# A four-layer graph network on one core: the last bias of each layer added by DMAs in DRAM instead of by GpSimd in SBUF

## The chip, the core and the metric

The kernel runs on one core of a Trainium2 chip. A core has TensorE (PE), VectorE (DVE), ScalarE (ACT), GpSimd (POOL) and SyncE (SP), each with an instruction queue of its own, and 16 DMA engines that move data between DRAM and SBUF, or within DRAM. DMAs are issued here from SyncE's queue and from GpSimd's. The metric is the device time of one execution in microseconds (us), less being better.

## What is computed

Four graph layers run one after the other on 1250 nodes of 768 features, over 20000 edges and one self loop per node. Each adds its input to its result and normalises:

```python
edge_index = jnp.stack([src, dst])
x = _layernorm(x + _L0_gnn_ref(x, edge_index, ...), axis=-1)   # GAT, 4 heads, elu, GAT
x = _layernorm(x + _L1_gnn_ref(x, edge_index, L1_gnn_W, L1_gnn_b), axis=-1)   # GCN
x = _layernorm(x + _L2_gnn_ref(x, edge_index, ...), axis=-1)   # GAT, relu, GAT
x = _layernorm(x + _L3_gnn_ref(x, ..., edge_index), axis=-1)   # GCN, relu, GCN
```

`_layernorm` subtracts the mean and divides by the deviation. Every `_Ln_gnn_ref` ends in a sum over edges to which a bias of 768 numbers is added, the same for all nodes:

```python
out = jax.ops.segment_sum(msg, dst, num_segments=n)
return out + b
```

The layer's residual sum is thus x + out + b, with b being `L0_b2`, `L1_b`, `L2_b2` and `L3_b2` in the kernel.

## The kernel before

The 1250 nodes are T = 10 blocks of P = 125. The edges become a dense matrix of counts (how many edges go from one node to another) that stays in DRAM, in `counts_dram`; a sum over edges is then a matrix product with tiles of it, in which a GAT layer first weighs each count by an exponential.

The opening, called graph, builds the counts block by block. VectorE writes one-hot rows into five slots (L1107, L1108) and TensorE multiplies them into PSUM (L1535). ScalarE copies a block out as `ct` (L823), GpSimd adds the diagonal for the self loops (L691) and writes a mask `m_out` (L695), VectorE sums degrees (`deg`, L1113), TensorE transposes the block (L1544) and ScalarE writes the transposed counts as `c_out` (L811). SyncE stores `m_out` (L541) and `c_out` (L543) into DRAM. Both are single buffers: GpSimd writes the next `m_out`, and ScalarE the next `c_out`, when the store before has landed. TensorE begins block b when `c_out` of block b - 2 is written, since both use the same PSUM banks:

```python
if later:
    hold(pe, c_ready, b - 1 + 1)
```

Ahead of that loop SyncE issues loads of the edges, of attention vectors (`a1_row`), of 4 MB of weights (`w1_rows`) and of four blocks of x. GpSimd issues ten fills of `heads_dram` with zeros (L684) and two fills of blocks of `y_dram` (L686), then starts its part of the loop. These fills only give the semaphores of the stores their first counts.

The last aggregation of each layer is the stage called along. It goes over the nodes in NC2 = 5 chunks of two blocks. In a chunk the counts come in ten tiles `c_in`, in a ring of five (L620); of each tile a high part `p_hi` (ScalarE) and a low part `p_lo` (VectorE, L1352) are made, in GAT layers after the exponential and the multiplication with the count (L1345), and TensorE multiplies them with the node features (L1826). After tile 8 of a chunk TensorE also transposes the finished blocks of the chunk before (L1575). Layers 0 and 2 end in a GAT stage, layers 1 and 3 in a GCN stage.

For the two blocks of a chunk SyncE loads the residual (x or `y_dram` of the layer before) into `ev`, behind tile 8 of the same chunk in its queue (L650). GpSimd adds the bias to it, out of `bias_row`, which SyncE loads at the start of each stage (L644, L768). VectorE then adds the scaled product to the residual (L1463), takes statistics (L1469, L1471) and normalises (L1479), and GpSimd stores the two blocks to `y_dram` or `out` (L774). Each step waits on semaphores; the order on each engine is that in which the program is written, where the work on chunk c - 1 stands among the tiles of chunk c.

Of the kernel before, what the change touches and what calls it, by code (L numbers as in the profile page):

```python
# [27 lines left out]
ALU = mybir.AluOpType  # L28
ACT = mybir.ActivationFunctionType
AX = mybir.AxisListType  # L30
ds = bass.ds

N, D, E = 1250, 768, 20000
HEADS, HID = 4, 512
P = 125
# [47 lines left out]
def build(nc, x, src, dst, L0_W1, L0_a1s, L0_a1d, L0_b1, L0_W2, L0_a2s, L0_a2d, L0_b2, L1_W, L1_b,  # L83
# [3 lines left out]
    masks_dram = nc.dram_tensor("masks_dram", (T, P, N), BF16, kind="Internal").ap()  # L87
    heads_dram = nc.dram_tensor("heads_dram", (T, P, D), F32, kind="Internal").ap()
    y_dram = [nc.dram_tensor(f"y{n}_dram", (T, P, D), F32, kind="Internal").ap() for n in range(3)]
    x_blocks = x.rearrange("(t p) f -> t p f", p=P)  # L90
    out_blocks = out.rearrange("(t p) f -> t p f", p=P)

    with ExitStack() as ctx:
        place = [0]

        def at(name, shape, dt, offset=None):

            size = mybir.dt.size(dt)
            for n in shape[1:]:
                size *= n  # L100
            if offset is None:
                offset = place[0]
                place[0] += (size + 31) // 32 * 32
            return nc.alloc_sbuf_tensor_at(name, shape, dt, offset=offset)
# [4 lines left out]
        def sem(name):  # L109
            return ctx.enter_context(nc.semaphore(name))  # L110
# [20 lines left out]
        ws = at("ws", [128, 2, D], F32)  # L131
        ev = at("ev", [128, 4, D], F32)
        bias_at = place[0]
        bias_row = at("bias_row", [P, D], F32)
        a_at = place[0]
        a_row = at("a_row", [128, 2, D], F32)
        ident = at("ident", [128, 128], F32)
# [127 lines left out]
        ev_scaled, ev_act, ev_exp, ev_done = sem("ev_scaled"), sem("ev_act"), sem("ev_exp"), sem("ev_done")  # L265
        b_in = sem("b_in")

        agg2_mm, agg2_read, res_in, res_ready = sem("agg2_mm"), sem("agg2_read"), [sem(f"res_in{i}") for i in range(2)], sem("res_ready")
        bias_in, var_ready, std_ready, ln_step = sem("bias_in"), sem("var_ready"), sem("std_ready"), sem("ln_step")
        stored = [sem(f"stored{i}") for i in range(2)]  # L270


# [246 lines left out]
        def _(sp):  # L519
# [115 lines left out]
            def along(n, kind, layer, following, eps):  # L635
                hold(sp, ev_done, n["f1"] + 2)
                sp.wait_ge(fold_low, T + 2)
                if layer:
                    for r in range(2):
                        hold(sp, stored[r], 16 * n["c2"] + 16)  # L640
                res = x_blocks if layer == 0 else y_dram[layer - 1]
                hold(sp, res_ready, 2 * n["c2"])
                last_bias = (L0_b2, L1_b, L2_b2, L3_b2)[layer]
                sp.dma_start(bias_row[:], last_bias.rearrange("(a f) -> a f", a=1).broadcast_to([P, D])  # L644
                             ).then_inc(bias_in, 16)

                def residual(c):
                    for r in range(2):
                        hold(sp, agg2_read, 2 * n["c2"] + 2 * c + 1)
                        sp.dma_start(ev[:P, 2 + r, :], res[ds(2 * c + r, 1)].rearrange("t p f -> (t p) f")  # L650
                                     ).then_inc(res_in[r], 16)

                residual(0)
                counts(n, 0, 0, BW, 0, hook_weights(n, following))
                with sp.Fori(1, NC2) as c:
                    counts(n, c, 1, BW, c * BW, lambda s: residual(c) if s == 8 else None)
# [7 lines left out]
        def _(pool):  # L664
# [4 lines left out]
            def graph():  # L669
# [12 lines left out]
                pool.wait_ge(graph_const, 2)  # L682
                for t in range(T):
                    pool.dma_start(heads_dram[t], zeros[:]).then_inc(sum_added[t % 2], 16)  # L684
                for r in range(2):
                    pool.dma_start(y_dram[0][r], zeros[:]).then_inc(stored[r], 16)  # L686

                def block(b, r, _):
                    hold(pool, ct_out, b + 1)
# [71 lines left out]
            def along(n, kind, layer, following, eps):  # L761
                dest = out_blocks if layer == 3 else y_dram[layer]

                def residual(c):
                    for r in range(2):
                        pool.wait_ge(bias_in, 16 * (layer + 1))
                        pool.wait_ge(res_in[r], 16 * (n["c2"] + c + 1))
                        nc.gpsimd.tensor_tensor(ev[:P, 2 + r, :], ev[:P, 2 + r, :], bias_row[:],  # L768
                                                ALU.add).then_inc(res_ready, 1)

                def store(c):
                    for r in range(2):
                        pool.wait_ge(y_ready, 2 * (n["c2"] + c) + r + 1 + 1)
                        pool.dma_start(dest[ds(2 * c + r, 1)].rearrange("t p f -> (t p) f"), ev[:P, r, :]  # L774
                                       ).then_inc(stored[r], 16)

                residual(0)
                for s in range(T):
                    hook_weights(n, following, s)
                with pool.Fori(1, NC2) as c:  # L780
                    store(c - 1)
                    residual(c)
                store(NC2 - 1)
                if layer == 3:
                    for r in range(2):
                        pool.wait_ge(stored[r], 16 * (n["c2"] + NC2) + 16)
# [265 lines left out]
        def _(dve):  # L1052
# [387 lines left out]
            def along(n, kind, layer, following, eps):  # L1440
# [3 lines left out]
                def statistics(c, bank):  # L1444
                    link = chain_from(ln_step, n["ln"] + c * ln_links(kind, eps))
                    dve.wait_ge(y_ready, 2 * (n["c2"] + c) + 1)
                    for r in range(2):
# [8 lines left out]
                            by = rden[:, r, 1:2]  # L1456
                        else:
                            by = dinv[:, ds(2 * c + r, 1)]
                        dve.wait_ge(res_ready, b + 1)
                        dve.wait_ge(stored[r], 16 * (n["c2"] + c) + 16)  # L1460
                        dve.wait_ge(y_turned, n["y"] + (2 if layer == 3 else 2 * c + r + 1))
                        y = ev[:P, r, :]
# [432 lines left out]
```

## Time and profile before

| | |
|---|---|
| time, median of 3 runs | 2312.23 us (2305.11 to 2313.48) |
| profiled execution | span 2302.2 us from the first to the last instruction; its own time lies among the runs above, 2.9 to 11.3 us over the span |
| TensorE busy | 81% |
| VectorE busy | 63% |
| ScalarE busy | 32% |
| GpSimd busy | 22% |
| DMA | 69 GB/s over the span |

The profile is of one execution. Its page gives busy times, a picture in 40 slices, DMA queues and the costliest groups; the trace behind it answers what an engine did in a stretch and what ended its waits. q1 is the queue of the DMAs that SyncE issues, q0 of those that GpSimd issues. The share of a queue is the time that its packets took, out of the time of all 16 engines in the stretch.

### The profile page before, as it was taken

To read this page: it belongs to the slowest core of one execution; us is meant where nothing else is said; L and a number is where in the kernel's file an instruction comes from. 1 tells how busy PE (TensorE), PEld (TensorE's weight loads), DVE (VectorE), ACT (ScalarE), POOL (GpSimd) and SP (SyncE) were. 2 spreads that over 40 slices of the span, in tenths; PEclk is the share of its full clock that TensorE was granted. 3 is DMA by queue.
4 is the path that set the end of the run, shared out by engine and by line. 5 is a ranking of instruction groups with operands and counts; after the bars stand their busy time and mean duration, and the time that the engine had idled before them with its cause. 6 is when DMAs were issued, how large, how long until landed. Compare 5 with 4: busy or idle time off the path is not lost. (4 is left out here: it accounts for less than half of the span.)

```text
span 2302.2 us, 32863 instructions
## 1 busy us (share of the span) xinstructions
PE 1870.2 (81%) x9334; PEld 1686.4 (73%) x9334; DVE 1457.6 (63%) x2554; ACT 740.0 (32%) x1394; POOL 516.2 (22%) x387
## 2 busy tenths in 40 slices
PE   6775777877886788778928888999789988899995
PEld 4553466866786678767928888869687988899985
DVE  8998459754975596569557745644862477433344
ACT  0112234423442343235324432222431244333221
POOL 3221104221422141224143111210520021010012
PEclk9987798989898989888969999999899999999998
DMA  6113221241134113311433231322100222211023
GB/s 233 35 33 77 77 70 49 66 100 42 44 77 83 49 38 79 79 54 37 102 111 92 78 95 32 113 67 77 50 24 11 83 77 78 66 35 39 26 73 97
DMA packets 107104, 158.15 MB, mean 69 GB/s; under 512 B 46553, under 2 KB 69213, under 8 KB 105985
## 3 DMA queue, kind: packets, MB, share of 16 engines
q1 hardware_dynamic: 96801, 119.59, 16.9%
q0 software_dynamic: 10208, 37.43, 7.7%
q8 instruction: 42, 0.69, 0.1%
q14 instruction: 53, 0.43, 0.1%
HBM read 115.42 MB, written 41.58 MB: 68 GB/s over the span
## 5 line engine op out<-in xcount | busy, mean ns | idle before, releaser
L1763 PE MATMUL ps<-p_hi,h_hi 125*128 125x418 f32 x840 | 305.6, 392 | 134.3 <-DVE p_lo L1352 49.6
L1708 PE MATMUL ps<-w_hi,ys_hi 128*125 128x384 f32 (+1 forms) x840 | 305.1, 363 | 27.9 <-ACT ys_hi L896 13.0
L1708 PE MATMUL ps<-w_lo,ys_hi 128*125 128x384 f32 (+1 forms) x840 | 302.6, 360 | 0.0
L1708 PE MATMUL ps<-w_hi,ys_lo 128*125 128x384 f32 (+1 forms) x840 | 301.6, 359 | 0.0
L1763 PE MATMUL ps<-p_hi,h_lo 125*128 125x418 f32 x840 | 291.1, 376 | 0.0
L1763 PEld LDWEIGHTS ps<-p_hi,h_hi 125*128 125x128 f32 x840 | 172.9, 206 | 159.1 <-DVE p_lo L1352 53.1
L1826 PE MATMUL ps<-h_hi,p_hi 125*125 125x384 f32 (+1 forms) x800 | 206.2, 361 | 61.0 <-DVE p_lo L1352 52.2
L1763 PE MATMUL ps<-p_lo,h_hi 125*128 125x418 f32 x660 | 251.3, 381 | 0.0
L966 ACT ACTIVATE tb<-tb,s 125x418 f32<-125x418 f32 (+1 forms) x250 | 144.7, 587 | 240.7 <-DVE tb L1338 240.3
L1345 DVE SCALAR_TENSOR_TENSOR tb<-tb,c_in 125x418 f32<-125x418 f32 (+1 forms) x250 | 187.6, 750 | 47.1 <-ACT tb L966 36.6
L748 POOL TENSOR_TENSOR acc<-acc,tb 125x418 f32<-125x418 f32 x135 | 163.5, 1211 | 195.8 <-DVE tb L1345 192.5
L1826 PEld LDWEIGHTS ps<-h_hi,p_hi 125*125 125x125 f32 x800 | 148.9, 198 | 77.1 <-DVE p_lo L1352 42.7
L1338 DVE SCALAR_TENSOR_TENSOR tb<-x_row,s,y_row 125x418 f32<-125x418 f32 (+3 forms) x250 | 179.2, 724 | 31.4 <-ACT y_row L888 16.0
L1826 PE MATMUL ps<-h_lo,p_hi 125*125 125x384 f32 (+1 forms) x800 | 198.8, 351 | 0.0
L1708 PEld LDWEIGHTS ps<-w_hi,ys_hi 128*125 128x125 f32 x840 | 159.1, 189 | 45.3 <-issue 17.1
L1763 PEld LDWEIGHTS ps<-p_hi,h_lo 125*128 125x128 f32 x840 | 172.7, 206 | 4.5
L1535 PE MATMUL ps<-oh_src,oh_dst 125*125 125x416 bf16 (+1 forms) x600 | 136.0, 386 | 48.0 <-DVE oh_dst L1108 47.4
L1286 DVE SCALAR_TENSOR_TENSOR h_lo<-ps,h_hi 125x512 f32 (+3 forms) x60 | 46.8, 780 | 193.2 <-ACT h_hi L917 192.4
L1708 PEld LDWEIGHTS ps<-w_hi,ys_lo 128*125 128x125 f32 x840 | 159.0, 189 | 11.9
L1708 PEld LDWEIGHTS ps<-w_lo,ys_hi 128*125 128x125 f32 x840 | 159.2, 189 | 10.9
L977 ACT ACTIVATE p_hi<-tb 125x418 fp32r<-125x418 f32 (+1 forms) x250 | 122.4, 490 | 126.9 <-DVE tb L1345 80.2
L1352 DVE TENSOR_TENSOR p_lo<-tb,p_hi 125x418 fp32r<-125x418 f32 (+1 forms) x250 | 144.5, 578 | 23.6 <-ACT p_hi L977 21.9
(158 smaller groups left out, 3266.0 us busy)
## 6 DMA issues: line engine op xcount, KB each, us to landing
c_in<-counts_dram SPq DMA_DIRECT2D x180, 102.1 KB
mask_in<-masks_dram SPq DMA_DIRECT2D x60, 305.2 KB
ws<-in_L_gnn_W_dram SPq DMA_DIRECT2D x46, 384.0 KB, 3.4
heads_dram<-add POOLq DMA_DIRECT2D x40, 375.0 KB, 4.8
c_in<-counts_dram SPq DMA_DIRECT2D x200, 61.0 KB
y_dram<-ev POOLq DMA_DIRECT2D x30, 375.0 KB, 4.5
ev<-y_dram SPq DMA_DIRECT2D x30, 375.0 KB
ev<-in_x_dram SPq DMA_DIRECT2D x20, 375.0 KB
```

Source lines behind the costliest of these rows:

```text
L748: nc.gpsimd.tensor_tensor(acc[:], acc[:], tb[:, s % RING, :], ALU.add).then_inc(acc_done, 1)
L966: nc.scalar.activation(tb[:, s % RING, 0:width], tb[:, s % RING, 0:width], ACT.Exp, bias=s02[:, s:s + 1]).then_inc(e_ready, 1)
L977: nc.scalar.activation(p_hi[:, s % RING, 0:width], tile, ACT.Copy).then_inc(p_high, 1)
L1286: nc.vector.scalar_tensor_tensor(out=h_block(h_lo, width, t), in0=ps_block(product_bank(r, beside == "rows"), width), scalar=1.0 if scale ...
L1338: nc.vector.scalar_tensor_tensor(out=tb[:, s % RING, 0:width], in0=x_row[:P, ds(off, width)], scalar=s08[:, s:s + 1], in1=y_row[:, ds(off, ...
L1345: nc.vector.scalar_tensor_tensor(out=tb[:, s % RING, 0:width], in0=tb[:, s % RING, 0:width], scalar=1.0, in1=c_in[:, s % RING, 0:width], o ...
L1352: nc.vector.tensor_tensor(p_lo[:, s % RING, 0:width], tile[:, s % RING, 0:width], p_hi[:, s % RING, 0:width].bitcast(F32), ALU.subtract).t ...
L1535: last = pe.matmul(ps[:P, 3 * r + k, 0:w], oh_dst[:, slot, :], oh_src[:, slot, o:o + w], start=start, stop=stop)
L1708: last = pe.matmul(ps[:P, product_bank(r, with_rows) + j, 0:bw], (ys_hi, ys_lo)[a][:, r, k, :], w[b][:, o:o + bw], start=(k == 0 and m == ...
L1763: last = pe.matmul(ps[:, first_bank(fb, c) + f, 0:TW], h_view((h_hi, h_lo)[a], width)[:, s, f * 128:(f + 1) * 128], (p_hi, p_lo)[b][:, s % ...
L1826: last = pe.matmul(ps[:P, bank + 2 * r + j, 0:w], (p_hi, p_lo)[a][:, s % RING, r * P:(r + 1) * P], h_view((h_hi, h_lo)[b], D)[:, s, j * HA ...
```

## The change

`bias_row` and GpSimd's adds are gone. A new DRAM tensor `x0_dram` gets a copy of x, onto which a DMA then adds `L0_b2` in every row. The three `y_dram` tensors, to which the layers 0 to 2 store their results, are filled beforehand with the bias of the layer that reads them as its residual, and the stores add onto that. All this is issued by GpSimd in the opening; ahead of the addition onto `x0_dram` it waits for the copy. VectorE waits for the residual's load itself, and the stage along begins on GpSimd with waits for the fills. The last layer's store to `out` is a plain one as before.

```diff
@@ -87,6 +87,7 @@
     y_dram = [nc.dram_tensor(f"y{n}_dram", (T, P, D), F32, kind="Internal").ap() for n in range(3)]
+    x0_dram = nc.dram_tensor("x0_dram", (T, P, D), F32, kind="Internal").ap()
...
@@ -131,7 +132,7 @@
         bias_at = place[0]
-        bias_row = at("bias_row", [P, D], F32)
+        place[0] += 320
...
@@ -638,11 +639,8 @@
                 if layer:
                     for r in range(2):
                         hold(sp, stored[r], 16 * n["c2"] + 16)
-                res = x_blocks if layer == 0 else y_dram[layer - 1]
-                hold(sp, res_ready, 2 * n["c2"])
-                last_bias = (L0_b2, L1_b, L2_b2, L3_b2)[layer]
-                sp.dma_start(bias_row[:], last_bias.rearrange("(a f) -> a f", a=1).broadcast_to([P, D])
-                             ).then_inc(bias_in, 16)
+                sp.wait_ge(x0_ready, 16)
+                res = x0_dram if layer == 0 else y_dram[layer - 1]
...
@@ -682,8 +680,18 @@
                 for t in range(T):
                     pool.dma_start(heads_dram[t], zeros[:]).then_inc(sum_added[t % 2], 16)
+
+                def rows_of(bias, blocks):
+                    return bias.rearrange("(t p f) -> t p f", t=1, p=1).broadcast_to([blocks, P, D])
+
+                pool.dma_start(x0_dram, x_blocks).then_inc(x0_in, 16)
                 for r in range(2):
-                    pool.dma_start(y_dram[0][r], zeros[:]).then_inc(stored[r], 16)
+                    half = slice(r * (T // 2), (r + 1) * (T // 2))
+                    pool.dma_start(y_dram[0][half], rows_of(L1_b, T // 2)).then_inc(stored[r], 16)
+                pool.dma_start(y_dram[1], rows_of(L2_b2, T)).then_inc(bias_set, 16)
+                pool.dma_start(y_dram[2], rows_of(L3_b2, T)).then_inc(bias_set, 16)
+                pool.wait_ge(x0_in, 16)
+                pool.dma_start(x0_dram, rows_of(L0_b2, T), accum_op=ALU.add).then_inc(x0_ready, 16)
...
@@ -761,26 +769,22 @@
-                def residual(c):
-                    for r in range(2):
-                        pool.wait_ge(bias_in, 16 * (layer + 1))
-                        pool.wait_ge(res_in[r], 16 * (n["c2"] + c + 1))
-                        nc.gpsimd.tensor_tensor(ev[:P, 2 + r, :], ev[:P, 2 + r, :], bias_row[:],
-                                                ALU.add).then_inc(res_ready, 1)
-
                 def store(c):
                     for r in range(2):
                         pool.wait_ge(y_ready, 2 * (n["c2"] + c) + r + 1 + 1)
-                        pool.dma_start(dest[ds(2 * c + r, 1)].rearrange("t p f -> (t p) f"), ev[:P, r, :]
-                                       ).then_inc(stored[r], 16)
-
-                residual(0)
+                        to = dest[ds(2 * c + r, 1)].rearrange("t p f -> (t p) f")
+                        if layer == 3:
+                            pool.dma_start(to, ev[:P, r, :]).then_inc(stored[r], 16)
+                        else:
+                            pool.dma_start(to, ev[:P, r, :], accum_op=ALU.add).then_inc(stored[r], 16)
+
+                for r in range(2):
+                    pool.wait_ge(stored[r], 16)
+                pool.wait_ge(bias_set, 32)
                 for s in range(T):
                     hook_weights(n, following, s)
-                with pool.Fori(1, NC2) as c:
-                    store(c - 1)
-                    residual(c)
-                store(NC2 - 1)
+                with pool.Fori(0, NC2) as c:
+                    store(c)
...
@@ -1456,7 +1460,7 @@
-                        dve.wait_ge(res_ready, b + 1)
+                        dve.wait_ge(res_in[r], 16 * (n["c2"] + c + 1))
```

What stands at the start of GpSimd's program, before (the DMAs, then block 0's diagonal and mask):

```order
L680 IOTA lim_i 125x192
L684 DMA heads_dram<-zeros 125x768 x10
L686 DMA y_dram<-zeros 125x768 x2
L691 TENSOR_TENSOR ct<-ct,ident 125x125
L695 TENSOR_SCALAR m_out<-ct 125x1250
```

And after the change, in the same place (`x_dram` stands for `x0_dram` and the names of the biases are joined into one):

```order
L678 IOTA lim_i 125x192
L682 DMA heads_dram<-zeros 125x768 x10
L687 DMA x_dram<-in_x_dram 64x15000
L690 DMA y_dram<-in_L_gnn_b_dram 625x1x768 x2
L691 DMA y_dram<-in_L_gnn_b_dram 1250x1x768
L692 DMA y_dram<-in_L_gnn_b_dram 1250x1x768
L694 DMA x_dram<-in_L_gnn_b_dram 1250x1x768
L699 TENSOR_TENSOR ct<-ct,ident 125x125
L703 TENSOR_SCALAR m_out<-ct 125x1250
```

Two fills of 125 rows have become a copy of all of x, the three bias fills (the first in two halves of 625 rows) and the addition onto `x0_dram`, and block 0's diagonal stands behind the last of them.

In the stage along of layer 1 GpSimd's program before, from the weights' low parts to the end of the loop's body (the `ISA`, `REGISTER_ALU` and branch rows belong to the queue, not to the engine):

```order
L701 TENSOR_TENSOR w_lo<-ws,w_hi 128x768 x6
L780 UNCONDITIONAL_BRANCH
L780 ISA
L774 ISA
L774 DMA y_dram<-ev 125x768
L773 REGISTER_ALU
L774 ISA
L774 DMA y_dram<-ev 125x768
L767 ISA
L768 TENSOR_TENSOR ev<-ev,bias_row 125x768 x2
```

And after:

```order
L709 TENSOR_TENSOR w_lo<-ws,w_hi 128x768 x6
L786 UNCONDITIONAL_BRANCH
L786 ISA
L779 ISA
L779 DMA y_dram<-ev 125x768
L774 REGISTER_ALU
L779 ISA
L779 DMA y_dram<-ev 125x768
L786 REGISTER_ALU
L786 COMPARE_AND_BRANCH
```

The loop over the chunks keeps its two stores and loses the two adds.

SyncE's program at the start of layer 1's stage, before:

```order
L644 DMA bias_row<-in_L_gnn_b_dram 125x768
L650 DMA ev<-y_dram 125x768 x2
L620 DMA c_in<-counts_dram 125x250 x3
L583 DMA a_row<-in_L_gnn_att_src_dram 128x768
L583 DMA a_row<-in_L_gnn_att_dst_dram 128x768
```

And after:

```order
L648 DMA ev<-y_dram 125x768 x2
L621 DMA c_in<-counts_dram 125x250 x3
L584 DMA a_row<-in_L_gnn_att_src_dram 128x768
L584 DMA a_row<-in_L_gnn_att_dst_dram 128x768
L592 DMA ws<-in_L_gnn_W_dram 128x768
```

The load of the bias row ahead of the residual and the count tiles is gone; layer 0's stage starts in the same way.

## Rows read from the trace of the kernel before

**Rows 1.** Page, part 2: busy tenths in 40 slices of 57.6 us.
```profile
DVE  8998459754975596569557745644862477433344
...
DMA  6113221241134113311433231322100222211023
```

**Rows 2.** Timeline of GpSimd, opening: start us, length us, what [idle before].
```profile
10.04 1.05 POOL L686 DMA_DIRECT2D y_dram<-zeros  x2
...
49.70 4.84 POOL L695 TENSOR_SCALAR m_out<-ct 125x1250 bf16<-125x1250 f32 x1 [1.84 <-DMA masks_dram<-m_out]
```

**Rows 3.** Timeline of ScalarE, 40 to 66 us.
```profile
61.89 1.34 ACT L811 ACTIVATE c_out<-ps 125x500 int16<-125x500 f32 x3 [15.07 <-PE ps L1544]
```

**Rows 4.** Timeline of VectorE, 36 to 70 us.
```profile
39.88 1.45 DVE L1113 TENSOR_REDUCE deg<-ct 125x1250 f32 x1
```

**Rows 5.** Timeline of SyncE's queue (SPq), opening.
```profile
5.34 2.53 SPq L536 DMA_DIRECT2D w_rows<-in_L_gnn_W_dram  x4
...
7.91 23.87 SPq L523 DMA_DIRECT2D ev<-in_x_dram  x4
```

**Rows 6.** DMA queues, 10 to 30 us: packets, MB, share of 16 engines.
```profile
q1 hardware_dynamic: 692, 5.14, 60.9%
q0 software_dynamic: 695, 3.32, 40.0%
```

**Rows 7.** DMA queues at 0 to 60, 40 to 45, 50 to 55 us.
```profile
q0 software_dynamic: 960, 4.61, 18.5%
...
q1 hardware_dynamic: 220, 0.65, 32.2%
...
q1 hardware_dynamic: 657, 0.16, 23.5%
```

**Rows 8.** 450 to 456 us, fills that accumulate: DMA queue, then GpSimd's issue of one.
```profile
q0 software_dynamic: 278, 0.74, 79.3%
...
457.57 0.84 POOL L730 DMA_DIRECT2D heads_dram<-add  x1 [5.69 <-DVE add L1198]
```

**Rows 9.** DMA issues, 0 to 60 us: count, KB each, median us to landing.
```profile
y_dram<-zeros POOLq DMA_DIRECT2D x2, 375.0 KB, 24.6
```

**Rows 10.** Tile bias_row: duration ns min/median/max, first and last start.
```profile
L768 POOL TENSOR_TENSOR ev<-ev,bias_row x40: 1799/1846/2059, 1206.2 to 2280.7; 125x768 f32<-125x768 f32 x40
...
L644 SPq DMA_DIRECT2D bias_row<-in_L_gnn_b_dram x4: 257/271/273, 1197.2 to 2135.4; - x4
```

**Rows 11.** Timelines of VectorE, GpSimd and TensorE, layer 0, one chunk.
```profile
1251.16 0.41 DVE L1345 SCALAR_TENSOR_TENSOR tb<-tb,c_in 125x250 f32<-125x250 f32 x1
...
1252.23 3.65 POOL L768 TENSOR_TENSOR ev<-ev,bias_row 125x768 f32<-125x768 f32 x2
...
1252.99 3.17 DVE L1345 SCALAR_TENSOR_TENSOR tb<-tb,c_in 125x250 f32<-125x250 f32 x1 [1.09 <-DMA c_in<-counts_dram]
...
1256.08 0.41 DVE L1352 TENSOR_TENSOR p_lo<-tb,p_hi 125x250 fp32r<-125x250 f32 x1
...
1257.10 0.51 PE L1826 MATMUL ps<-h_hi,p_hi 125*125 125x384 f32 x2
```

**Rows 12.** Timelines of VectorE and TensorE, layer 1, one chunk.
```profile
1479.09 1.06 DVE L1352 TENSOR_TENSOR p_lo<-c_in,p_hi 125x250 fp32r<-125x250 int16 x1 [3.94 <-ACT p_hi L977]
...
1480.20 0.98 PE L1826 MATMUL ps<-h_hi,p_hi 125*125 125x384 f32 x4 [0.51 <-DVE p_lo L1352]
...
1482.09 0.42 DVE L1352 TENSOR_TENSOR p_lo<-c_in,p_hi 125x250 fp32r<-125x250 int16 x1 [0.55 <-ACT p_hi L977]
```

**Rows 13.** Chain that ended last, layer 3: start us, length us, what.
```profile
2246.94 1.07 DVE p_lo L1352
```

**Rows 14.** Timelines of VectorE, GpSimd and TensorE, start of layer 0.
```profile
1210.60 1.57 DVE L1345 SCALAR_TENSOR_TENSOR tb<-tb,c_in 125x250 f32<-125x250 f32 x1 [1.95 <-DMA c_in<-counts_dram]
...
1210.09 1.80 POOL L768 TENSOR_TENSOR ev<-ev,bias_row 125x768 f32<-125x768 f32 x1 [2.11 <-DMA ev<-in_x_dram]
...
1213.37 0.98 PE L1826 MATMUL ps<-h_hi,p_hi 125*125 125x384 f32 x2 [7.85 <-DVE p_lo L1352]
```

More of the change, by code:

```diff
@@ L266, in build @@
         b_in = sem("b_in")
-        agg2_mm, agg2_read, res_in, res_ready = sem("agg2_mm"), sem("agg2_read"), [sem(f"res_in{i}") for i in range(2)], sem("res_ready")
-        bias_in, var_ready, std_ready, ln_step = sem("bias_in"), sem("var_ready"), sem("std_ready"), sem("ln_step")
+        agg2_mm, agg2_read, res_in = sem("agg2_mm"), sem("agg2_read"), [sem(f"res_in{i}") for i in range(2)]
+        x0_in, x0_ready, bias_set, var_ready, std_ready, ln_step = sem("x0_in"), sem("x0_ready"), sem("bias_set"), sem("var_ready"), sem("std_ready"), sem("ln_step")
         stored = [sem(f"stored{i}") for i in range(2)]
```

## The prediction

> **What bounds the kernel now.** I read the page's slices first: VectorE is busy at nine tenths in the first slices of 57.6 us, where the edge counts are built, and the DMA engines, idle for most of the program, are loaded in the very first slice [rows 1]. So I looked there next, since the change puts all of its new transfers there. The timelines of the opening show a loop over ten blocks of some 19 us: ScalarE writes `c_out` of block 1 at 61.89 us, released by TensorE and not by a DMA [rows 3]. But once a DMA does end a wait: GpSimd's `m_out` of block 1 stood 1.84 us for the mask store of block 0 [rows 2], which is queued behind four loads of x whose issue alone held SyncE's queue for 23.87 us [rows 5]. The opening is thus bound by VectorE, with DMA close behind in its first 50 us. For the later stages I read the timeline of one chunk in each of the stages called along. In layer 0 TensorE runs from tile to tile, and VectorE is ahead of it [rows 11]. In layers 1 and 3 the count tile behind the residual loads comes late and all engines meet there [rows 12, 13].
>
> **What goes: 40 GpSimd adds.** Each takes 1.846 us [rows 10], 73.8 us in all, beside other work. But they slow VectorE: in layer 0 two of them run from 1252.23 to 1255.88, and a `tb` multiply of 0.41 us that starts among them takes 3.17, that is 2.76 more [rows 11]. This happens once a chunk, in four chunks of layers 0 and 2 each. I cost its end at nothing there: the next `p_lo` is done at 1256.49 (1256.08 and 0.41), and TensorE, still busy, takes that tile at 1257.10; the tile after it has the transposes ahead of it too. In layers 1 and 3 the subtraction `p_lo` of the late tile takes 1.06 or 1.07 instead of 0.42 us beside an add, and in layer 1 TensorE waits 0.51 us for just that tile [rows 12, 13]. Four chunks of each: 8 x 0.65 = 5.2 us gained.
>
> The bias load at each stage's start goes from SyncE's queue. The later ones are issued during the product ahead of their stage (layer 3's at 2135.4 [rows 10]), so I count 0 for them. Layer 0's stands at 1197.2 [rows 10], and behind it came the count tiles for which VectorE waited 1.95 us; its multiply then took 1.57 instead of 0.41 us beside an add that started at 1210.09, and TensorE waited for that tile [rows 14]. The load is 3.0 us of five engines (0.384 MB at the rate of [rows 7] worked out below), so both go: 3.1 us gained. VectorE now waits on `res_in` itself; the load lands before GpSimd's add, so nothing is later.
>
> **What is added in the stages: 30 stores that add.** A plain 375 KB fill moves 26.0 GB/s per engine (4.61 MB in 18.5% of 16 x 60 us) [rows 7], an accumulating one 9.7 (0.74 MB in 79.3% of 16 x 6 us) [rows 8]. For 0.384 MB on 16 engines that is 0.92 against 2.47 us, 1.55 more per store and 3.1 per pair. Issuing one costs GpSimd 0.84 instead of 0.53 us [rows 8, 2], where it has nothing else to do. The late count tile shares engines with the pair. In layers 0 and 2 it delays the same tile by 3.1 us at most, where the adds, now gone, delayed it by 2.76: the 0.34 between them is within the 0.61 us of cover. In layer 1 TensorE has none: between 0 and 4 x 3.1 = 12.4 us; I take half, 6.2, since the tile overlaps a part of the pair. Layer 3 stores as before. Sum of the stages: 6.2 - 5.2 - 3.1 = -2.1, with -8.3 and +7.2 (no gain in layer 0) as ends.
>
> **What is added at the start.** GpSimd's two 375 KB fills become a copy of x, three bias fills and an accumulating fill, 3.84 MB each: 15.36 MB of DRAM-to-DRAM copies and 3.84 MB accumulated. All go into GpSimd's queue, behind the ten `heads_dram` fills. Two things wait.
>
> First, GpSimd stands until the copy of x has landed, then issues the accumulation, and only then adds the diagonal of block 0, which VectorE's `deg` needs at 39.88 us [rows 4]. The two zero fills that now stand where the copy will stand landed 24.6 us after their issue at 10.04 [rows 9, 2], at about 35; the copy's 3.84 MB take 9.2 us at 26.0 GB/s on 16 engines, from about 31: 40 to 41 us. With 0.84 to 8.4 us of issue (once, or ten times, the issue of 125 rows) and the add, the diagonal comes 2 to 10 us late.
>
> Second, and more, SyncE's stores of the masks and counts share the engines with the backlog. Between 10 and 30 us, with both queues full, the two queues moved 692 and 695 packets [rows 6]: they take turns packet by packet, whatever the size. The count store of block 0 is 1250 packets of 250 B on five engines, 250 each; each must let one of GpSimd's pass. At the 4.8 KB of those rows (3.32 MB in 695 packets) the new transfers are 250 packets an engine in all, and the x loads let some pass first; so the store ends when the backlog ends. ScalarE may not overwrite `c_out` for block 1 before that, and TensorE starts block 3 only when `c_out` of block 1 is written. That was due at 61.89 us [rows 3]. VectorE can run five one-hots ahead and then stops, and behind it the whole program: here is no cover.
>
> When does the backlog end on these five engines? I add the engine time of all that passes them, from the first large load at 5.34 us [rows 5]. SyncE's queue: six loads of 1 MB, 6.29 MB at 26.4 GB/s (5.14 MB in 60.9% of 16 x 20 us [rows 6]) on 16 engines, 14.9 us; four x loads, 1.54 MB at 25.2 GB/s on five engines (0.65 MB in 32.2%, or 5.15 of 16 engines [rows 7]), 12.2 us; a mask store, 2.5 us by the same rate; a count store, 1250 x 28.6 ns / 5 = 7.2 us (657 packets in 23.5% of 16 x 5 us [rows 7]). Together 36.8 us. GpSimd's queue: ten fills, 3.84 MB, 9.2 us; the accumulation at 9.7 GB/s, 24.7 us; and the copies. The same ledger for the kernel before (5.3 + 36.8 + 11.1 for twelve fills) gives 53.2 us, and the count packets indeed run in the row of 50 to 55 us [rows 7], so the way of adding holds.
>
> A plain copy from DRAM to DRAM stands nowhere in this trace. Its ends are the nearest rows: 26.0 GB/s, a fill that only writes DRAM, and 9.7 GB/s, the accumulation, which reads and writes it and has a third stream. So 36.9 to 99.0 us for 15.36 MB. A copy has one stream less than the one and one DRAM side more than the other; I take the mean rate, 17.9 GB/s, 53.8 us. Then the backlog ends at 5.3 + 36.8 + 9.2 + 53.8 + 24.7 = 129.8 us (112.9 and 175.0 at the ends), and ScalarE goes on 67.9 us late (51.0 and 113.1). GpSimd's own lateness lies inside this. Blocks 4 to 9 then run as before, with the DMA engines free again.
>
> The Trainium skill, DMA: Bandwidth & Descriptors, Latency and other measured facts, has copies between HBM tensors at 214 GB/s per direction. By that estimate the copies take 71.8 us and the kernel 2396; no run here shows it yet, and it lies inside the bounds.
>
> **The sum.** The page's span is 2302.2 us; the three runs shown have a median of 2312.2, 10.0 above it, which I keep as what lies around the span. 2302.2 + 10.0 + 67.9 - 2.1 = 2378 us.
>
> **Rivals.** *The stores are not held up* (10%): the engines serve the small packets ahead of the copies. For it: 250 B packets cost 28.6 ns. Against: the equal packet counts. Then only GpSimd's wait remains, taken as 6 us: 2312 + 6 - 2 = 2316.
>
> *The copies run on few engines* (15%). SyncE's 125-row transfers use 5.15 of 16 engines, GpSimd's fills all of them together with SyncE's [rows 7, 6]; on which a 625- or 1250-row transfer runs no row shows. If the two halves take five engines and the others ten, with SyncE's five always among them, each of the four fills costs such an engine 14.8 us at 26.0 GB/s, the accumulation 39.6, the copy of x 9.2: 108.0 instead of 78.5 us, an end at 159.3, ScalarE 97.4 us late and a time of 2408. The Trainium skill states that rule in DMA: Bandwidth & Descriptors, Why a DMA increments its semaphore by 16 and not by 1: the largest number up to 16 that divides the slowest dimension, 5 for 625 and 10 for 1250. SyncE's rows of 125 agree with it, at 5.15 engines.
>
> *Faster* (6%): the start is hidden after all, since blocks 0 to 2 have slack, and the adds were what TensorE waited for in layers 0 and 2 too: 8 x 2.76 + 5.2 + 3.1 = 30.4 us gained, 2282. It decides if GpSimd passes its wait before 39.9 us and the count store lands before 61.9. For it speaks the 3.17 us multiply, against it TensorE, busy until after the delayed tile is done, and the ledger.
>
> **Chances and range.** The forecast has 69%, its own range 2355 to 2432. About 0.5% (11.6 us) is what a measurement of this kernel can tell from no change. Faster 6%; within it 10%, the first rival; slower 84%, the forecast and the second rival. The range 2325 to 2430 leaves out the faster case, the hidden one and little above.
>
> **What would show it.** In the trace of the changed kernel: ScalarE's `c_out` of block 1 released by the DMA of `counts_dram` at 113 to 175 us instead of 61.89; TensorE and VectorE idle for tens of us before block 3; GpSimd's diagonal of block 0 at 41 to 50 us; GpSimd's queue busy to about 130 us, with over 23 MB in it. In layer 3 the chunk's late subtraction at 0.42 us; in layer 1 the late tile up to 3 us later. I am wrong if ScalarE's second `c_out` stands near 62 to 70 us, and wrong in the rate if it stands before 113 or after 175.

## The result, and the profile after

The changed kernel takes 2363.94 us, median of 4 runs (2360.89 to 2370.58); the kernel before, on the same chip, 2312.86. The ratio is 1.0225, 95% interval 1.019 to 1.026: slower by 44 to 60 us. 2378 was forecast. Two profiles are compared below that lie at opposite ends of their kernels' spread: the one of before has a span of 2302.2 us, that of after, of the slowest run, 2368.8.

Page of after, the slices of 59.2 us (those of before: [rows 1]), GpSimd's queue, and TensorE's group of the one-hot products:

```profile
PE   5147667786888677877892999789889989899996
...
DVE  6259855975497559656946763654585456534244
...
DMA  9821232125113311332153332242110113401013
...
q0 software_dynamic: 18160, 55.89, 12.3%
...
L1539 PE MATMUL ps<-oh_src,oh_dst 125*125 125x416 bf16 (+1 forms) x600 | 136.0, 386 | 111.9 <-ACT c_out L815 70.9
```

VectorE, at nine tenths in the second and third slice before, falls to 2 and 5 there, and the DMA engines, at 6 and 1 in the first two slices before, stand at 9 and 8. TensorE lost 70.9 us waiting for one `c_out`. ScalarE's timeline shows which, and GpSimd's what stood ahead of it; the counterparts are [rows 2, 3]:

```profile
49.08 1.34 ACT L815 ACTIVATE c_out<-ps 125x500 int16<-125x500 f32 x3 [20.11 <-PE ps L1548]
139.51 1.34 ACT L815 ACTIVATE c_out<-ps 125x500 int16<-125x500 f32 x3 [80.89 <-DMA counts_dram<-c_out]
```

```profile
10.05 0.53 POOL L687 DMA_DIRECT2D x_dram<-in_x_dram  x1
...
43.99 1.96 POOL L694 DMA_DIRECT2D x_dram<-in_L_gnn_b_dram  x1 [29.08 <-DMA x_dram<-in_x_dram]
45.11 1.33 POOL L699 TENSOR_TENSOR ct<-ct,ident 125x125 f32<-125x125 f32 x1
...
83.97 4.44 POOL L703 TENSOR_SCALAR m_out<-ct 125x1250 bf16<-125x1250 f32 x1 [24.58 <-DMA masks_dram<-m_out]
```

`c_out` of block 1 is written at 139.51 instead of 61.89 us, 77.6 later, and stood 80.89 us for the count store of block 0. GpSimd passes its own wait at 43.99 and adds the diagonal at 45.11; that is hidden inside. The DMA issues of the opening, with KB and us from issue to landing:

```profile
y_dram<-in_L_gnn_b_dram POOLq DMA_DIRECT2D x2, 3750.0 KB, 85.3
...
x_dram<-in_x_dram POOLq DMA_DIRECT2D x1, 3750.0 KB, 33.6
...
x_dram<-in_L_gnn_b_dram POOLq DMA_DIRECT2D x1, 3750.0 KB, 98.9
```

The accumulation, issued at 43.99, lands at 142.9, 3.4 us behind the count store: store and backlog end nearly together.

For the rest I followed the same VectorE instructions through both traces and noted how far they had moved: +77.6 at that `c_out`, then -4.0 over the start of layer 0, -8.6 over layer 0's chunks, +6.3 over layer 1, -10.5 over layer 2, -0.1 over layer 3. That is +60.7 of the two spans' 66.6. The other 5.9 us arose mainly in the heads of layer 0, which the change doesn't touch. The profiles of the kernels below move by 0 to 13 us too between 350 and 1190 us of before's program, all but one by more than 2, so before's profile is likely a fast one there; nothing else is concluded from it.

The gain of layers 0 and 2 can be read in one chunk. VectorE in after, at the place that answers to [rows 11]:

```profile
1359.07 0.41 DVE L1349 SCALAR_TENSOR_TENSOR tb<-tb,c_in 125x250 f32<-125x250 f32 x1
...
1360.82 0.42 DVE L1349 SCALAR_TENSOR_TENSOR tb<-tb,c_in 125x250 f32<-125x250 f32 x1 [1.00 <-DMA c_in<-counts_dram]
```

The second multiply takes 0.42 us where it took 3.17. All 250 of them by line, before and after (busy us, mean ns):

```profile
L1345 DVE SCALAR_TENSOR_TENSOR tb<-tb,c_in 125x418 f32<-125x418 f32 (+1 forms) x250 | 187.6, 750 | 47.1 <-ACT tb L966 36.6 <-DMA c_in<-counts_dram 10.3
```
```profile
L1349 DVE SCALAR_TENSOR_TENSOR tb<-tb,c_in 125x418 f32<-125x418 f32 (+1 forms) x250 | 160.9, 644 | 49.2 <-ACT tb L970 40.5 <-DMA c_in<-counts_dram 8.5
```

26.7 us of VectorE's time are gone. And TensorE's timeline of before, one chunk behind the one of [rows 11], shows what this was worth, which the prediction had not looked at:

```profile
1283.86 0.62 PE L1826 MATMUL ps<-h_hi,p_hi 125*125 125x384 f32 x2 [2.10 <-DVE p_lo L1352]
```

There TensorE waits 2.10 us for just that tile, and again at 1310.73. In after it does not.

### The profile page after: what moved, and what is told of

It is laid out like the page before. It is cut to its first block and busy times, and to the rows that moved or that the text cites. A ratio compares the mean times of both kernels' runs of the same rounds, so it can differ in the third digit from the quotient of the medians.

```text
span 2368.8 us, 32823 instructions
## 1 busy us (share of the span) xinstructions
PE 1867.7 (79%) x9334; PEld 1681.4 (71%) x9334; DVE 1428.3 (60%) x2554; ACT 740.2 (31%) x1394; POOL 455.7 (19%) x351
## 5 line engine op out<-in xcount | busy, mean ns | idle before, releaser
L1712 PE MATMUL ps<-w_hi,ys_hi 128*125 128x384 f32 (+1 forms) x840 | 305.2, 363 | 27.9 <-ACT ys_hi L900 13.2
L1539 PE MATMUL ps<-oh_src,oh_dst 125*125 125x416 bf16 (+1 forms) x600 | 136.0, 386 | 111.9 <-ACT c_out L815 70.9
L1539 PEld LDWEIGHTS ps<-oh_src,oh_dst 125*125 125x125 bf16 x600 | 86.8, 155 | 158.7 <-issue 71.2
L1349 DVE SCALAR_TENSOR_TENSOR tb<-tb,c_in 125x418 f32<-125x418 f32 (+1 forms) x250 | 160.9, 644 | 49.2 <-ACT tb L970 40.5
L1111 DVE TENSOR_SCALAR oh_src<-iota,src_col 125x1250 bf16<-125x1250 f16 x200 | 119.4, 597 | 80.0 <-PE ps L1539 76.0
L1628 PE MATMUL ps<-w_hi,ys_hi 128*125 128x384 f32 (+1 forms) x320 | 115.4, 361 | 62.2 <-issue 48.1
```

The costliest lines, as they stand in the source:

```text
L1111: nc.vector.tensor_scalar(oh_src[:, slot, :], iota[:], src_col[:, col], None, ALU.is_equal)
L1349: nc.vector.scalar_tensor_tensor(out=tb[:, s % RING, 0:width], in0=tb[:, s % RING, 0:width], scalar=1.0, in1=c_in[:, s % RING, 0:width], o ...
L1539: last = pe.matmul(ps[:P, 3 * r + k, 0:w], oh_dst[:, slot, :], oh_src[:, slot, o:o + w], start=start, stop=stop)
L1628: last = pe.matmul(ps[:P, 4 + 2 * r + j, 0:w], (ys_hi, ys_lo)[a][:, r, k, :], w2[b][:, k, o:o + w], start=(k == 0 and m == 0), stop=(k == ...
L1712: last = pe.matmul(ps[:P, product_bank(r, with_rows) + j, 0:bw], (ys_hi, ys_lo)[a][:, r, k, :], w[b][:, o:o + bw], start=(k == 0 and m == ...
```

## The experiments

Eleven kernels were run, three groups with runs of the kernel before on the same chip; ratios are to those.

**The opening alone.** The kernel before, with the opening's transfers of the change added, into tensors that nobody reads; the stages stay as they were.

```diff
+pool.dma_start(x0_dram, x_blocks).then_inc(x0_in, 16)
+    pool.dma_start(z_dram[0][half], rows_of(L1_b, T // 2)).then_inc(stored[r], 16)
+pool.dma_start(z_dram[1], rows_of(L2_b2, T)).then_inc(bias_set, 16)
...
+pool.dma_start(x0_dram, rows_of(L0_b2, T), accum_op=ALU.add).then_inc(x0_ready, 16)
```

> The kernel before plus the opening's new transfers alone (copy of x, three bias fills into tensors that nobody reads, the wait for the copy, the accumulation); the stages and GpSimd's adds stay. Theory: the opening costs more than the whole change does, since the stages gain: c_out of block 1 is released by the count store at about 139 us, and the time is 2313 + 75 to 78 = 2388 to 2391 us. Rival: the opening costs just what the change costs and the stages cancel, 2364. Second rival: the accumulating stores cost much of the 51 us, and this kernel stays under 2350.

2389.76 us, ratio 1.0337 (1.0311 to 1.0363). ScalarE in this kernel:

```profile
138.25 1.34 ACT L826 ACTIVATE c_out<-ps 125x500 int16<-125x500 f32 x3 [80.27 <-DMA counts_dram<-c_out]
```

The opening costs 78.6 us (2389.76 less 2311.21 of before). It is more than the whole loss, so the rest of the change gains: 2389.76 against 2363.94, 25.8 us by the medians, 20.0 by the spans of the two profiles.

**No adds.** The kernel before without GpSimd's 40 adds; the loads stay.

```diff
-                        nc.gpsimd.tensor_tensor(ev[:P, 2 + r, :], ev[:P, 2 + r, :], bias_row[:],
-                                                ALU.add).then_inc(res_ready, 1)
...
-                        dve.wait_ge(res_ready, b + 1)
+                        dve.wait_ge(res_in[r], 16 * (n["c2"] + c + 1))
```

> The kernel before without GpSimd's 40 adds; the last biases are left out, the bias loads stay. Theory: the adds stall VectorE and this ends on the path in layers 0 and 2, so their chunks get 2.2 to 2.7 us shorter: 8 x 2.4 = 19 us, the start of layer 0 gains 1, layer 1 up to 2.6, layer 3 nothing: 2313 - 20 to 23 = 2290 to 2293 us. Rival (the prediction's step): layers 0 and 2 gain nothing, layers 1 and 3 gain 5.2 and the start of layer 0 1.2: 2306 us.

2292.06 us, ratio 0.9913 (0.9895 to 0.993): 19.2 us. In its trace layer 0 gains 10 us and layer 2 10.5. In layer 0 the first delayed multiply costs nothing (27.4 us from store to store with and without the adds); the next two stretches between stores are 2.1 and 3.8 us shorter than before, as TensorE's waits say.

**The accumulation later.** The changed kernel, with GpSimd's wait and the accumulation moved behind the loop of the opening.

```diff
-                pool.wait_ge(x0_in, 16)
-                pool.dma_start(x0_dram, rows_of(L0_b2, T), accum_op=ALU.add).then_inc(x0_ready, 16)
...
                 graph_blocks(pool, block)
+                pool.wait_ge(x0_in, 16)
+                pool.dma_start(x0_dram, rows_of(L0_b2, T), accum_op=ALU.add).then_inc(x0_ready, 16)
```

> The changed kernel with the wait for the copy of x and the accumulation onto it moved behind the loop over the ten blocks; copy and fills stay at the start. Theory: the count store of block 0 ends with the backlog, which now lacks the accumulation and ends with the fills: c_out of block 1 at 105 to 112 us instead of 139.5, the time 2364 - 28 to 34 = 2330 to 2336 us. Rival: GpSimd's wait for the copy is what costs; without it c_out of block 1 stands at 62 to 70 and the time is about 2290 us. Second rival: the fills alone hold everything, c_out stays near 139 and the time near 2364.

2362.54 us, ratio 1.0221 (1.0203 to 1.0239), where 2330 to 2336 was expected, though `c_out` of block 1 came 35 us earlier:

```profile
104.06 1.34 ACT L815 ACTIVATE c_out<-ps 125x500 int16<-125x500 f32 x3 [55.47 <-DMA counts_dram<-c_out]
```

Where the 35 us went stands in the waits between 200 and 330 us (total, times, longest), and for before, under it, in the same view:

```profile
PEld ps L1579 <- DMA ev<-in_x_dram: 57.5, 6, 45.7
...
DVE r_row L1183 <- DMA w_rows<-in_L_gnn_W_dram: 24.4, 1, 24.4
```
```profile
PEld ps L1575 <- DMA ev<-in_x_dram: 28.6, 6, 12.0
```

The accumulation landed 46.4 us after its issue at 247.8, and the loads of x and of weights that the next stage needs at once went beside it. The stall only moved.

**In pieces.** The changed kernel, but the opening's transfers go in pieces of one block, each behind the mask of a block.

```diff
+                def fills(b):
...
+                    pool.dma_start(x0_dram[ds(b - 1, 1)], rows_of(L0_b2, 1), accum_op=ALU.add).then_inc(x0_ready, 16)
+                    pool.dma_start(x0_dram[one], x_blocks[one]).then_inc(x0_in, 16)
...
+                    for y, bias in zip(y_dram[1:], (L2_b2, L3_b2)):
+                        pool.dma_start(y[one], rows_of(bias, 1)).then_inc(bias_set, 16)
```

> The changed kernel with its opening's transfers in pieces of one block, issued by GpSimd behind the mask of each of the ten blocks (one block's copy of x, its accumulation one block later, and one block of each fill). Theory: the backlog never lasts longer than a few us, the count store lands before the next block needs it, and the opening is as long as before to within 4 us, so what is left is the gain of the stages, some 18 us: 2313 - 18 + 0 to 4 = 2295 to 2299 us. Rival: each block loses some us to the transfers, 10 x 3 = 30 us: 2325 us. Second rival: the stages gain nothing, 2313.

2305.38 us, ratio 0.9986 (0.9968 to 1.0003), 59 below the changed kernel but 6 above what was expected. `c_out` of block 1 is back at 64.16 us. The missing part shows in GpSimd's timeline:

```profile
219.43 0.89 POOL L713 DMA_DIRECT2D x_dram<-in_L_gnn_b_dram  x1 [8.37 <-DMA x_dram<-in_x_dram]
219.99 0.92 POOL L734 DMA_DIRECT2D w_rows<-in_L_gnn_W_dram  x1
```

GpSimd stands for the last block's copy, and behind that wait are loads of weights: +1 us at 200 us of the program has become +8.4 at 300.

**The last piece behind the weights.**

```diff
-                pool.wait_ge(x0_in, 16 * T)
-                pool.dma_start(x0_dram[T - 1:T], rows_of(L0_b2, 1), accum_op=ALU.add).then_inc(x0_ready, 16)
...
                 split_w1(0)
+                pool.wait_ge(x0_in, 16 * T)
+                pool.dma_start(x0_dram[T - 1:T], rows_of(L0_b2, 1), accum_op=ALU.add).then_inc(x0_ready, 16)
```

> The spread kernel, with GpSimd's wait for the last block's copy and the last accumulation moved behind GpSimd's loads and splits of the first weights. Theory: the 7 us that the spread kernel lost between 240 and 290 us come from GpSimd's wait of 8.4 us ahead of the weight loads; they are gone, GpSimd issues w_rows as early as before, and the time is 2297-2300, 0.995 of the time before. Rival (the loss comes from the DMA engines being shared with the pieces, or from other things in the stage of the heads): 2303-2307.

2302.03 us, ratio 0.9945 (0.9926 to 0.9964): by the ratio as the theory had it, by the time between its 2297 to 2300 and the rival's 2303 to 2307. The two kernels' intervals just miss each other, and in this profile the opening itself is 6 to 8 us late, as a count store released `c_out` again (after 22.07 us in block 2), so the pieces can still cost time there. The trace shows the wait's part: from 214 to 318 us of before's program VectorE's lateness grows from 8.1 to 8.6 us here, and from 2.5 to 8.4 in the kernel with the wait.

**Plain stores.** The kernel in pieces, with stores that don't add.

```diff
-                        if layer == 3:
-                            pool.dma_start(to, ev[:P, r, :]).then_inc(stored[r], 16)
-                        else:
-                            pool.dma_start(to, ev[:P, r, :], accum_op=ALU.add).then_inc(stored[r], 16)
+                        pool.dma_start(to, ev[:P, r, :]).then_inc(stored[r], 16)
```

> The kernel of the spread run (the opening's transfers in pieces of one block each, 0.9986 of the time before), but the stores of the stages along are plain ones, so the biases of layers 1 to 3 are left out of the result. Theory, as the prediction has it: the accumulating stores delay the late count tile of layer 1 and nothing else, so the time falls by the shift that layer 1 showed, 6 to 8 us, to 2297-2300, about 0.995 of the time before, and the chunks of layer 1 take 17.3 us again instead of 19.5; layers 0 and 2 stay as they are. Rival (the stores cost nothing, layer 1's shift has another cause): 2304-2307, and the chunks of layer 1 stay at 19.5.

2303.45 us, ratio 0.9954 (0.9935 to 0.9972), too near 0.9986 to decide by time alone. The traces decide: over layer 1's chunks this kernel moves by 0.2 us against before; the changed kernel and the two in pieces, all with adding stores, move by 6.5 to 7.3, and over the other layers this kernel and the one in pieces are alike. ScalarE's waits for count tiles in three chunks of layer 1 (total, times, longest), for after (1525 to 1590 us) and for this kernel (1455 to 1510); before has 20.2 us in 14 there:

```profile
ACT p_hi L981 <- DMA c_in<-counts_dram: 24.2, 15, 6.8
```
```profile
ACT p_hi L986 <- DMA c_in<-counts_dram: 16.6, 13, 7.2
```

**On sixteen engines.** The changed kernel; every fill and the accumulation in two DMAs, the first of 1248 (or 624) rows.

```diff
+                    cut = lo + (hi - lo) // 16 * 16
+                    pool.dma_start(rows[lo:cut, :], of.broadcast_to([cut - lo, D]), **kw).then_inc(sem, 16)
+                    pool.dma_start(rows[cut:hi, :], of.broadcast_to([hi - cut, D]), **kw).then_inc(rest, 16)
```

> The changed kernel, but each bias fill and the accumulation go in two DMAs, the first with a number of rows that 16 divides (1248 of 1250, 624 of 625), the second with the rest. Theory of the rival on few engines (a transfer of 625 rows runs on 5 engines, of 1250 on 10, so that from 85 us on less than 16 engines work): all engines get the same share; what the engines did after 85 us, 72.6% of 15 us, 50.4% of 25 us and some 35% of 15 us of 16 engines, takes 29 us at full use, so ScalarE's second c_out stands at 112-120 us instead of 139.5 and the time is 2338-2346. Theory of a common limit in DRAM, or of engines that share alike already: 135-142 us and 2360-2368.

2382.85 us, ratio 1.0302 (1.0276 to 1.0328): slower still, and both theories missed.

```profile
149.87 1.34 ACT L818 ACTIVATE c_out<-ps 125x500 int16<-125x500 f32 x3 [91.36 <-DMA counts_dram<-c_out]
```

GpSimd's queue from 110 to 120 us, when it accumulates, in after and then here (packets, MB, share of 16 engines):

```profile
q0 software_dynamic: 320, 0.98, 50.5%
```
```profile
q0 software_dynamic: 392, 1.40, 92.7%
```

Nearly all engines work now and move more in all, but each at 9.4 GB/s (1.40 MB in 92.7% of 16 x 10 us) instead of 12.1. The fills lose even in all: from 45 to 70 us 4.72 MB, where after moved 6.14. So the second rival's rule on the number of engines holds, and more engines don't make the backlog shorter; something common to these transfers limits them.

**What the fills read.** The changed kernel twice more: filled from zeros in SBUF, and filled with the rows of x.

```diff
+                        pool.dma_start(y[t], zeros[:]).then_inc(bias_set, 16)
```
```diff
-                pool.dma_start(y_dram[1], rows_of(L2_b2, T)).then_inc(bias_set, 16)
+                pool.dma_start(y_dram[1], x_blocks).then_inc(bias_set, 16)
```

> The changed kernel, but the y_dram tensors are filled from the zeros in SBUF, thirty DMAs of 125 rows, and not from the bias rows in DRAM (so the biases of layers 1 to 3 are left out of the result). The copy of x and the accumulation stay. Theory of the shared row (all engines read the same 3 KB of a bias in DRAM, and this caps the fills at some 150 to 230 GB/s, however many engines take part): the fills run at the 26 GB/s an engine of the zero fills, 11.52 MB in about 28 us instead of 55, and ScalarE's second c_out stands at 108-124 us instead of 139.5, the time is 2335-2352. Theory of a cap on writes to DRAM, or of the packets' turns alone: 134-145 us and 2358-2372.

> The changed kernel, but the y_dram tensors are filled with rows of x, one after the other, and not with one bias row repeated (so the result is not the reference's). These are copies from DRAM to DRAM of the same bytes, with 60000 B packets as the copy of x has. Theory of the shared row: they run at the rate of the copy of x, some 380 GB/s, 30 us for 11.52 MB instead of 55, and ScalarE's second c_out stands at 108-124 us, the time is 2335-2352. Theory of a cap on copies within DRAM whatever they read, as the prediction's mean rate had it: 134-145 us, 2358-2372. If it falls much under 108 us, the number of packets that each small packet lets pass counts too: these fills have a hundredth of the packets.

2349.02 us, ratio 1.0145 (1.0116 to 1.0173), and 2355.94, 1.0192 (1.0161 to 1.0224). `c_out` of block 1 stands at 121.08 and 128.93 us. GpSimd's queue from 45 to 70 us, in after, from SBUF, and with rows of x:

```profile
q0 software_dynamic: 1298, 6.14, 91.0%
```
```profile
q0 software_dynamic: 1728, 7.96, 88.3%
```
```profile
q0 software_dynamic: 181, 8.04, 95.8%
```

A few packets of the accumulation are among the first. From one repeated bias row the fills run at 16.9 GB/s an engine (6.14 MB in 91.0% of 16 x 25 us), from SBUF at 22.5, as copies of distinct rows at 21.0. So a copy within DRAM is no slower than such a fill in itself, and reading the same 3 KB again and again is the likely brake. It is not isolated: the copies of x go in packets of 60000 B, the fills in packets of 6144 B, and no run read distinct rows of DRAM in packets that small (from SBUF, packets of 6144 B ran at the 22.5). The second kernel missed its bounds by 5 us: its accumulation, still from a bias row, landed only at 124.1 us. Whether the row is also what makes the accumulation slow on sixteen engines is open, as no run changed its source.

**The biases after the stages.** In pieces for x alone; the stores plain, and one accumulating DMA adds the next layer's bias onto all of `y_dram` later. No fills, no adds.

```diff
+            def set_bias(n, layer):
+                for r in range(2):
+                    pool.wait_ge(stored[r], 16 * n["c2"] + 16)
+                pool.dma_start(y_dram[layer], rows_of((L1_b, L2_b2, L3_b2)[layer], T), accum_op=ALU.add
+                               ).then_inc(bias_set, 16)
```

> Meant to beat both: x is copied and its bias added in one-block pieces during the opening, the last piece behind the weight loads; the stores of the stages along are plain, and GpSimd adds the next layer's bias onto the whole of y_dram by one accumulating DMA after the stage has stored it, in stretches where the DMA engines have little to do. No bias fills, no adds on GpSimd. Theory (the adds cost 19 us, the pieces of the opening cost 2, stores that add cost layer 1 some 6): the time is that of the kernel without the adds, 2292, plus up to 5: 2291-2298, 0.991-0.994 of the time before. Rival (a whole-tensor accumulation of 46 us delays the loads of the stage behind it, as it did when it stood behind the opening's loop): 2305-2340.

2302.59 us, ratio 0.9946 (0.9929 to 0.9964): better than both kernels, short of the theory by 5. Layer 2 starts 13.5 us late, and there VectorE waits for masks:

```profile
DVE junk L1265 <- DMA mask_in<-masks_dram: 19.2, 5, 8.5
```

GpSimd has nothing to do in that product, so it issued the accumulation at 1530.82, at once, and beside the mask loads. The next kernel moves that one DMA behind the first chunk of the stage across:

```diff
-                if kind == "gat" and act == "relu":
-                    set_bias(n, 1)
...
                     sum_tiles(n, 0, lambda s: hook_weights(n, following, s))
+                    if act == "relu":
+                        set_bias(n, 1)
```

> The kernel of the run that added the biases after the stages, with one accumulation moved: that onto the output of layer 1 is issued behind the first chunk of layer 2's stage across instead of at once, where it ran beside the mask loads of layer 2's product (VectorE waited 19.2 us for masks there, TensorE's work behind it stood 13.7 us later). Theory: the 13.7 us are gone and nothing takes their place, since the DMA engines have little to do in that stretch: 2287-2293, 0.988-0.991 of the time before. Rival (the accumulation of 37 to 39 us delays the count tiles of the stage across instead): 2296-2304.

2285.16 us, ratio 0.9896 (0.9862 to 0.993), 28.6 below before in this group. Four of its six runs lie between 2280.34 and 2287.13, two at 2298.57 and 2302.36, and the interval just touches that of the kernel it was made from. VectorE's wait for masks between 1500 and 1700 us falls from 19.2 to 6.2 us. The accumulation now starts late:

```profile
1649.51 1.95 POOL L769 DMA_DIRECT2D y_dram<-in_L_gnn_b_dram  x1
```

It does meet something there, as the rival had it: beside it VectorE waits four times, 13.8 us in all, for count tiles of the stage across, and falls 11 us behind. But by 1720 us it has caught up, so nothing of this reaches the end of the stage.

## Why the prediction was right, and where it was not

*The wait that decides* was named rightly: the count store of block 0, behind GpSimd's backlog, holds ScalarE's second `c_out`, and nothing covers it. GpSimd's own wait was right as well: the diagonal came at 45.11 us (41 to 50 said), and VectorE's `deg` behind it 6.8 us late, at 46.69 instead of 39.88 (2 to 10 said). Both rivals with a hidden start fall: stores are held up, and ScalarE is released by them.

*The length of the backlog* was to be 129.8 us; it ends at 142.9, and ScalarE goes on at 139.5: 77.6 us late against 67.9. The term for the copies was near, by two errors: the copy of x is faster than taken (64 packets of 60000 B at 2.50 us each, 24.0 GB/s an engine), the fills are slower, 16.9 against 17.9. The prediction's other estimate, 71.8 us for the copies at 214 GB/s, was too long: even the fills, the slower part, ran at 246 GB/s (6.14 MB in 25 us). The step that failed is the accumulation, 24.7 us on all engines at 9.7 GB/s. An engine does 12.2 (1.47 MB in 50.4% of 16 x 15 us), but it has few of them; in the kernel that adds the biases after the stages such a transfer took 36.9 us from issue to landing (median of three). After, from 110 to 125 and from 130 to 140 us:

```profile
q0 software_dynamic: 480, 1.47, 50.4%
...
q0 software_dynamic: 185, 0.57, 29.1%
q1 hardware_dynamic: 187, 0.09, 4.8%
```

These are eight engines' worth and then five, as many as a count store uses; and in the second stretch the packets of the two queues take turns, 185 against 187. So the accumulation is drawn out on just the engines on which the store stands. What ends the store is its own count of turns: it has 250 packets an engine, and was through with them 3.4 us before the accumulation was. The prediction counted 250 of GpSimd's packets an engine, at 4.8 KB each; in the trace they are of 60000, 6144 and 3072 B, so it is partly luck that store and backlog end so near each other.

*The copies on few engines*, the second rival, had the accumulation's engines right. The Trainium skill gives the largest number up to 16 that divides the slowest dimension (DMA: Bandwidth & Descriptors, Why a DMA increments its semaphore by 16 and not by 1), 10 for 1250 rows. The trace agrees: between 88 and 98 us of the kernel filled from SBUF, where only the accumulation is left, the queue takes 64.1% of 16 engines, ten and a quarter. But its price, 29.5 us more than the forecast, did not come, and with sixteen engines the kernel is slower still (1.0302 against 1.0225). That an engine's rate doesn't depend on how many read one row was wrong; that SyncE's five are among a transfer's engines every time was assumed, and no run tested it.

*Layers 0 and 2 at nothing* was wrong: -8.6 and -10.5 us. The step that failed is reading the cover of 0.61 us from one chunk, the one of [rows 11], and applying it to eight: that was the first, in which TensorE happened to be behind. What was costed in the rival "faster", 8 x 2.76 = 22.1 us, is nearer to the 19.1 measured; only its start did not hide. The Trainium skill says that a VectorE instruction with two SBUF inputs contends with a GpSimd instruction that reads SBUF (SBUF — State Buffer, Who interferes with whom); the trace agrees with 3.17 us beside an add and 0.42 without.

*Layer 1*, +3.6 by the prediction (6.2 less 2.6), was +6.3. The half of 12.4 taken for the adding stores was about right: their landing went from 4.5 to 6.7 us, and each of the chunks waits longer for count tiles. The step that failed is the 2.6 from the faster `p_lo`: the four kernels without adds and with plain stores gain nothing over these chunks against before, but move by +0.2 to +1.2. *Layer 3*, -2.6, was -0.1. The late `p_lo` is at 0.43 us in the chain, as said, but a DMA stands before the next piece:

```profile
2296.45 0.43 DVE p_lo L1356
2297.11 3.82 DMA c_in<-counts_dram
...
2315.68 0.43 DVE p_lo L1356
2316.34 2.62 DMA c_in<-counts_dram
```

These pieces of DMA are 3.82, 2.62 and 4.15 us long in three chunks, where before's chain has 3.17, 3.10 and 3.47. In the first and the third the 0.65 thus went to the wait for the next count tile; in the second the tile before came 0.82 us later (9.82 against 9.00 in the chain). What sets these arrivals was not tested. *The start of layer 0*, -3.1, was -4.0.

So the stages sum to -16.9 where -2.1 was said, and the opening to +77.6 where +67.9 was said; the errors are of opposite sign, and the total came nearer than its terms, which is luck. The 10.0 us around the span were not around it: after's run of 2370.58 us has a span of 2368.8. But for these 1.8 they stand for the distance of before's profile from its median. All shifts given here are between two profiles whose spans differ by 66.6 us, where the medians differ by 51.1; what of the 15.5 us between them lies outside the heads is not shown.

## What to carry to other kernels

Work that is moved off an engine into "free" DMAs is paid where it is issued: find the next small store whose landing an engine waits for, and count what passes its DMA engines ahead of it; then place the transfer in a stretch where the engines that issue and load have nothing due, and check that the issuing engine's queue really waits until then. And before a delay is costed at nothing, look at every chunk of the loop, not at one: cover in the first chunk says nothing of the steady state.

## What was not expected of the hardware

A fill that reads one 3 KB row of DRAM again and again is slow: 246 GB/s in DMAs of 625 and 1250 rows (6.14 MB in 25 us), 189 in DMAs of 624 and 1248 (4.72 MB), against 318 from SBUF and 322 for distinct rows in the same 25 us. Adding engines lowered the rate of each from 16.9 to 13.1 GB/s. That the shared row is the cause is likely and not isolated, as the distinct rows also went in larger packets.
